# Residual rows kept in HBM, expert outputs added by DMA, one attention position without softmax, a ring of 8 experts

## What was changed

- b, d and e no longer hold X. b and e stream x in groups through a ring of 3 groups, b stores it to a new array x2; d streams tiles of x2 and stores them to x3, which e reads.
- c scales each output row by its weight (the table of slots now holds token and weight) and adds it by indirect DMA into x2 (even tiles) or into y2 (odd tiles). y2 is filled with zeros in b, on SyncE's queue ahead of c's weights. d loads a tile of x2 and one of y2 and adds them on GpSimd; its gathers and weighted adds on VectorE are gone.
- In c the row ids are loaded by SyncE 8 tiles ahead and the gathered rows have a ring of 4.
- In d the first position of a chunk, which attends to itself only, takes v as its output: no q projection, no scores, no softmax.
- The ring of f's weights has 8 places, all 8 filled during e.

```diff
@@ b, SyncE
             load_x(0)
 ...
-            for g in range(1, GROUPS):
+            for g in range(1, X_GROUPS):          # X_GROUPS = 3
                 load_x(g)
             sp.wait_ge(set_up, SET_UP)
+            sp.wait_ge(pad_ready, 3)
+            sp.dma_start(table.rearrange("(p s) two -> p s two", p=P), empty[:]).then_inc(rows_zeroed, 16)
             sp.dma_start(xs[TOKENS:ROWS, :], zrow[:]).then_inc(rows_zeroed, 16)
+            sp.dma_start(y2[0:TOKENS, :].rearrange("(t p) c -> p t c", p=P),
+                         zrow[:].unsqueeze(1).broadcast_to([P, TILES, C])).then_inc(rows_zeroed, 16)
             for e in range(E1):
                 for k, src in enumerate((w_gate, w_up)):
 ...
             for g in range(GROUPS):
                 sp.wait_ge(xn_ready, g + 1)
                 sp.dma_start(group_rows(xs[0:TOKENS, :], g), xn[:]).then_inc(xn_stored, 16)
+                if g > 0:
+                    store_x(g - 1)
+                    if g - 1 + X_GROUPS < GROUPS:
+                        sp.wait_ge(x_stored, 16 * g)
+                        load_x(g - 1 + X_GROUPS)
@@ c
-                pool.dma_start(ids[:, p, :], table[bass.ds(slot, P), :]).then_inc(ids_loaded[p], 16)
+                sp.dma_start(ids[:, r, :], table[bass.ds(slot, P), :]).then_inc(ids_loaded[r], 16)
-                act.dma_start(ys[bass.ds(ii * (2 * P) + p * P, P), :], y[:, p, :]).then_inc(stored[p], 16)
+                nc.gpsimd.indirect_dma_start((x2, y2)[r % 2], bass.IndirectOffsetOnAxis(ap=ids[:, r, 0:1], axis=0),
+                                             y[:, r % 2, :], None, compute_op=ALU.add).then_inc(added[r % 2], 16)
-                dve.tensor_copy(y[:, p, :], yp[:, p, :]).then_inc(y_ready, 1)
+                weight = ids[:, r, 1:2].bitcast(F32)
+                dve.tensor_scalar(y[:, p, :], yp[:, p, :], weight, None, ALU.mult).then_inc(y_ready, 1)
@@ d
-                    nc.gpsimd.indirect_dma_start(y[:, l % 2, t, :], None, ys, bass.IndirectOffsetOnAxis(
-                        ap=slot_now[:, l, t:t + 1], axis=0)).then_inc(gathered[l % 2], 16)
-                    ins = dve.scalar_tensor_tensor(out=x, in0=y[:, l % 2, t, :], scalar=weight, in1=x,
-                                                   op0=ALU.mult, op1=ALU.add)
+                sp.dma_start(x_tile(ch, l), rows(x2, ch, l)).then_inc(x_loaded[r], 16)
+                sp.dma_start(part[:, r, :], rows(y2, ch, l)).then_inc(x_loaded[r], 16)
+                nc.gpsimd.tensor_tensor(x_tile(ch, l), x_tile(ch, l), part[:, r, :], ALU.add).then_inc(x_summed, 1)
-                    project(n, l, 0, which == "first" and l == 0)
+                    if l > 0:
+                        project(ch, l, 0)
+            def alone(ch, l):
+                dve.tensor_copy(ao[:, l % Q_RING, :], tile_row(v, (ch % 2) * POS + l)).then_inc(ao_ready, 1)
+                sp.dma_start(rows(x3, ch, l), x_tile(ch, l)).then_inc(x_stored[r], 16)
@@ e and f
-RING = 4
-ROWS_RING = 2 * RING
+RING = 8
+Y_RING = 4
+ROWS_RING = 8
+            load_x(0)                              # e: from x3, ahead of the weights
 ...
+            for g in range(1, X_GROUPS):
+                load_x(g)
             for e in range(RING):                  # e: before the first store of xn
                 for dst, src, n in ((wg_ring[:, e, :, :], w_gate, CC), (wu_ring[:, e, :, :], w_up, CC),
                                     (wd_ring[:, e, :, :], w_down, 2)):
```

More of the change, by code:

```diff
@@ L975, in tile_slots @@
                 dve.tensor_copy(tile_expert[:], t_expert[:])
[L977 to L997, removed]
+            PER_TURN = 12
             def group(g, last):
@@ L1049, in first_ffn_experts @@
         w2_loaded = sem("c_w2_loaded")
[L1050 to L1052 removed]
+        ids_loaded = [sem(f"c_ids_loaded{r}") for r in range(UNROLL1)]
+        gathered = [sem(f"c_gathered{r}") for r in range(XG_RING)]
+        added = [sem("c_added0"), sem("c_added1")]
         x_turned = sem("c_x_turned")
@@ L1062, in first_ffn_experts, with number, later, exists @@
         carried = sem("c_carried")
-        N = 2 * PAIRS1
         def turns(eng, tile):
[L1067 to L1075, removed]
+            for r in range(UNROLL1):
+                tile(0, r)
+            with eng.Fori(1, TURNS1 - 1) as t:
+                for r in range(UNROLL1):
+                    tile(t, r)
+            for r in range(UNROLL1):
+                tile(TURNS1 - 1, r)
+        def number(t, r):
+            return t * UNROLL1 + r
+        def later(t, r, k):
+            return t + (r + k) // UNROLL1, (r + k) % UNROLL1
+        def exists(t, r):
+            return not isinstance(t, int) or 0 <= t < TURNS1
+        def least(t, r, k):
+            return not isinstance(t, int) or number(t, r) >= k
         block = ctx.enter_context(nc.Block())
@@ L1088, in _ @@
             sp.dma_start(w_p[:], w_qkv.rearrange("(c p) o -> p c o", p=P)).then_inc(qkv_loaded, 16)
+            with sp.Fori(1, TURNS1) as t:
+                for r in range(UNROLL1):
+                    load_ids(t, r)
         @block.gpsimd
         def _(pool):
[L1092 to L1096, removed]
-                pool.dma_start(ids[:, p, :], table[bass.ds(slot, P), :]).then_inc(ids_loaded[p], 16)
@@ L1113, in _, with turn_x @@
             turns(pool, tile)
+            for k in range(XG_RING):
+                add(*later(TURNS1 - 1, UNROLL1 - XG_RING, k), 2 * TILES1 - XG_RING + k)
+            for p in range(2):
+                pool.wait_ge(added[p], 16 * (TILES1 // 2))
         @block.tensor
         def _(pe):
[L1117 to L1122, removed]
+            def turn_x(t, r):
+                n = number(t, r)
+                pe.wait_ge(gathered[r % XG_RING], (t * (UNROLL1 // XG_RING) + r // XG_RING + 1) * 16)
+                if least(t, r, 2):
+                    pe.wait_ge(xgT_ready, n - 1)
@@ L1148, in down, with tile @@
                 ins.then_inc(y_full, 1)
-            def tile(ii, p, which):
-                first = which == "first" and p == 0
-                before = (ii if p else ii - 1, 1 - p)
-                e = load_expert(ii, p)
-                if not first:
+            def tile(t, r):
+                n, p = number(t, r), r % 2
+                before, after = later(t, r, -1), later(t, r, 1)
+                e = load_expert(t, r)
+                if least(t, r, 1):
                     e_before = load_expert(*before)
-                pe.wait_ge(xgT_ready, ii * 2 + p + 1)
-                if which != "first":
-                    pe.wait_ge(h_ready, ii * 2 + p - 1)
+                pe.wait_ge(xgT_ready, n + 1)
+                if least(t, r, 2):
+                    pe.wait_ge(h_ready, n - 1)
                 for c in range(CC):
@@ L1164, in tile @@
                                     start=(c == 0), stop=(c == CC - 1))
-                    if c == 1 and not first:
-                        turn_h(*before, which == "first")
+                    if c == 1 and least(t, r, 1):
+                        turn_h(*before)
                 ins.then_inc(up_full, 1)
-                if not (which == "last" and p == 1):
-                    turn_x(ii + 1 if p else ii, 1 - p, first)
-                if not first:
-                    if which == "first":
+                if exists(*after):
+                    turn_x(*after)
@@ L1172, in tile @@
+                if least(t, r, 1):
+                    if not least(t, r, 2):
                         pe.wait_ge(w2_loaded, 16 * E1)
-                    down(*before, which == "first", e_before)
-            turn_x(0, 0, True)
+                    down(*before, e_before)
+            turn_x(0, 0)
             pe.wait_ge(w13_loaded, 16 * 2 * E1)
             turns(pe, tile)
-            turn_h(PAIRS1 - 1, 1, False)
-            down(PAIRS1 - 1, 1, False, load_expert(PAIRS1 - 1, 1))
+            final = TURNS1 - 1, UNROLL1 - 1
@@ L1195, in tile @@
-            def tile(ii, p, which):
-                act.wait_ge(up_full, ii * 2 + p + 1)
-                if which != "first":
-                    act.wait_ge(h_ready, ii * 2 + p - 1)
-                nc.scalar.activation(sil[:, p, :], up[:, p, 0:H1], ACT.Silu).then_inc(sil_ready, 1)
-                if not (which == "last" and p == 1):
-                    take_x(ii + 1 if p else ii, 1 - p, which == "first" and p == 0)
-                if which != "first":
-                    store(ii - 1, p)
@@ L1207, in _ @@
+            take_x(0, 0)
             turns(act, tile)
-            for p in range(2):
-                store(PAIRS1 - 1, p)
-            for p in range(2):
-                act.wait_ge(stored[p], 16 * PAIRS1)
         @block.vector
         def _(dve):
-            def take_y(ii, p, start):
-                dve.wait_ge(y_full, ii * 2 + p + 1)
-                if not start:
-                    dve.wait_ge(stored[p], ii * 16)
-                dve.tensor_copy(y[:, p, :], yp[:, p, :]).then_inc(y_ready, 1)
@@ new lines, in take_h, with tile @@
+            def take_h(t, r):
```

(145 more changed lines are left out.)

495 lines of the change are left out of this document (270 added, 225 removed).

## What the kernel has to compute

```python
def _L0_ffn_ref(x, ...):                     # 8 experts, top 2
    ew, ei = jax.lax.top_k(xf @ gate_w.T, 2); ew = jax.nn.softmax(ew, axis=-1)
    routed = jnp.einsum('te,ted->td', comb, expert_out)   # comb: ew at ei
    return (routed + sgate * shared).reshape(Bb, Tt, Cc)
def _L1_attn_ref(x, weight_qkv, weight_out): # l = 8 positions, n = 512 columns
    attn = jnp.einsum('lnhd,mnhd->nhlm', q, k)
    attn = jax.nn.softmax(jnp.where(causal, attn, -jnp.inf), axis=-1)
    out = jnp.einsum('nhlm,mnhd->lnhd', attn, v).reshape(l, n, e)
    return jnp.einsum('lne,fe->lnf', out, weight_out)
x = x + _L0_attn_ref(_layernorm(x), ...)
x = x + _L0_ffn_ref(_layernorm(x), ...)
x = x + _L1_attn_ref(_layernorm(x), ...)
x = x + _L1_ffn_ref(_layernorm(x), ...)      # 64 experts of 512x192, top 6 of 4 sets
```

## Baseline

| what | value |
|---|---|
| time, median of 3 runs | 2945.09 us (2942.98 to 2951.48) |
| the profiled execution: its time / its span | 2950.36 us / 2948.7 us |
| PE busy | 2576.4 us, 87% |
| PE weight load / VectorE busy | 1439.2 us, 49% / 1414.0 us, 48% |
| ScalarE / GpSimd busy | 722.1 us, 24% / 888.1 us, 30% |
| DMA moved | 235.58 MB, mean 80 GB/s |
| mean granted TensorE clock | 0.93 of full speed |

### Profiler output for the unedited kernel

The page is one execution under the profiler, slowest core; times in us unless marked ns, Lnnn a source line. Parts: engine busy times, 40 slices in busy tenths (PEclk is TensorE's granted clock), DMA queues, the critical chain, the costliest instruction groups (busy, mean ns, idle before and its releaser), DMA issues. The chain is left out here.

```text
span 2948.7 us, 36295 instructions
## 1 busy us (share of the span) xinstructions
PE 2576.4 (87%) x11153; PEld 1439.2 (49%) x11154; DVE 1414.0 (48%) x2869; ACT 722.1 (24%) x1413; POOL 888.1 (30%) x1230
## 2 busy tenths in 40 slices
PE   7999999985899995899998899999779994788886
PEld 4666666643455452444444344444334541566654
DVE  5666666661223222122222698898846763122221
ACT  4555445541111110111111212222122220111110
POOL 1121122110121111232332454251007777344443
PEclk9999999996899998899999899999878977898998
DMA  2000000008201000422222211010032111699996
GB/s 100 1 29 28 28 28 28 14 15 283 51 15 25 18 14 4 171 89 89 93 89 93 72 43 43 22 43 8 0 119 61 61 61 31 166 256 240 250 250 163
DMA packets 116822, 235.58 MB, mean 80 GB/s; under 512 B 26000, under 2 KB 35344, under 8 KB 116752
## 3 DMA queue, kind: packets, MB, share of 16 engines
q10 hardware_dynamic: 34368, 89.67, 9.8%
q0 software_dynamic: 32640, 62.60, 9.0%
q1 hardware_dynamic: 49744, 82.45, 8.7%
HBM read 167.62 MB, written 67.03 MB: 80 GB/s over the span
## 5 line engine op out<-in xcount | busy, mean ns | idle before, releaser
L1390 PE MATMUL d_qkv_p<-w_p,d_xnT 128*128 128x512 f32 x768 | 346.9, 596 | 3.2 <-ACT d_xnT L1449 3.2
L1162 PE MATMUL c_up<-w,c_xgT 128*128 x576 | 274.0, 599 | 1.6 <-ACT c_xgT L1188 1.6
L409 ACT ACTIVATE a_w<-a_sc,a_shift 128x256 f32<-128x256 f32 (+3 forms) x512 | 229.0, 534 | 145.2 <-PE a_sc L322 142.4
L797 PE MATMUL b_up<-b_xnT,w_p 128*128 128x512 f32 x512 | 242.0, 636 | 23.6 <-DVE b_hT L1008 23.6
L1390 PEld LDWEIGHTS d_qkv_p<-w_p,d_xnT 128*128 128x128 f32 x768 | 142.1, 191 | 159.7 <-issue 156.0
L1797 POOL DMA_INDIRECT table<-e_token_now,e_slot_now x192 | 196.2, 1022 | 60.3 <-issue 60.1
L252 POOL TENSOR_TENSOR a_carrier<-a_shift 128x1 f32<-128x1 f32 x128 | 41.3, 323 | 518.8 <-ACT a_w L409 518.8
L797 PEld LDWEIGHTS b_up<-b_xnT,w_p 128*128 128x128 f32 x512 | 104.3, 206 | 155.1 <-issue 130.7
L1162 PEld LDWEIGHTS c_up<-w,c_xgT 128*128 128x128 f32 x576 | 105.1, 193 | 107.2 <-issue 107.2
L1407 PE MATMUL d_op<-d_wo,d_aoT 128*128 128x512 f32 x256 | 123.7, 629 | 38.3 <-ACT d_aoT L1467 38.3
L2213 PE MATMUL f_up<-wg_ring,f_xgT 128*96 128x192 f32 x512 | 105.8, 354 | 45.8 <-DMA wd_ring<-in_w_down_dram 44.1
(11 more groups left out here) (289 smaller groups left out, 4965.5 us busy)
## 6 DMA issues: line engine op xcount, KB each, us to landing
wg_ring<-in_w_gate_dram ACTq DMA_DIRECT2D x60, 384.0 KB, 5.0
wu_ring<-in_w_up_dram ACTq DMA_DIRECT2D x60, 384.0 KB, 6.4
wd_ring<-in_w_down_dram ACTq DMA_DIRECT2D x60, 384.0 KB, 7.5
expert_rows<-c_y ACTq DMA_DIRECT2D x72, 256.0 KB, 2.0
x<-a_xt SPq DMA_DIRECT2D x8, 1024.0 KB, 4.3
X<-x SPq DMA_DIRECT2D x8, 1024.0 KB, 14.8
rows<-b_xn SPq DMA_DIRECT2D x8, 1024.0 KB, 7.0
rows<-e_xn SPq DMA_DIRECT2D x8, 1024.0 KB, 4.2
```

The lines of the kernel that those rows point to most:

```text
L409: nc.scalar.activation(w[:, s % W_RING, r, P * kc:SEQ], sc[:, r, P * kc:SEQ], ACT.Relu, bias=shift[:], scale=ATTN_SCALE).then_inc(sc_taken, 1)
L797: ins = pe.matmul(up[:, 2 * (f % 2) + k, :], w[:, c, P * f:P * (f + 1)], xnT[:, c, :], start=(c == 0), stop=(c == CC - 1))
L1162: ins = pe.matmul(up[:, p, :], xgT[:, p, P * c:P * (c + 1)], w13[:, bass.ds(e * CC + c, 1), :].rearrange("p a f -> p (a f)"), start=(c == ...
L1390: ins = pe.matmul(qkv_p[:, j, :], xnT[:, l % 2, P * c:P * (c + 1)], w_p[:, c, C * j:C * (j + 1)], start=(c == 0), stop=(c == CC - 1))
```

## Timing with the edit

New time over old: 1.0105, so slower.

The changed kernel takes 2974.64 us (median of 4 runs, 2971.85 to 2980.38) against 2944.82 us (4 runs) for the kernel before: ratio 1.0105, 95% interval 1.0089 to 1.0122. That is 30 us slower, where 2941 us was forecast.

A forecast was written before the change was run, and what follows sets the result against it. TensorE bounds most of d, weight transfers f, and SyncE's queue ahead of the first store the starts of b and e. Terms +10 - 3 + 20 + 5 + 6 - 14 - 8 - 20 = -4 us gave 2941 us, range 2905 to 2975.

The forecast's parts named there:

- b's start (+10 forecast): Start of b: the queue ahead of the first store loses 5 MB of x, gains 8 MB of zeros; +10 us.
- a way to a slower result: In b, the 8 MB of zeros, written in rows of 2 KB, run at 200 GB/s instead of 350.
- e's start (+20 forecast): Start of e: 7.9 MB of x and experts ahead of the first store, 22 us, part hidden, then GpSimd's scatters; +20 us.
- f (-20 forecast, -7.5 measured): In f, bound by weight transfers: four experts (4.7 MB) fewer to load there give 18 to 20 us; -20 us.
- its way to the slow side: f gives back only 10 us because its adds set the pace; with zeros at 200 GB/s, about 2968 us.
- d (-22 forecast, of which 5 came): In d: -14 us from four q projections leaving a full TensorE, -8 us from weighted adds leaving VectorE.
- four q projections at 14 us: In d, four q projections leave a TensorE that is full, about 3.4 us per projection; -14 us.
- The other term: In d, VectorE loses the weighted adds and TensorE's scattered waits for it shrink; -8 us.
- b to c (-3 forecast, -17.8 measured): The end of b loses some index arithmetic; -3 us.
- c and the ways between stages: c keeps TensorE's pace, its adds off that path; last adds before d +6 us, reading x3 before e +5 us.
- c to d: Between c and d, the last adds must land; +6 us.
- d to e: Reading x3 ahead of the weights that end a 10.20 us wait, with the store before it; +5 us.

## Afterwards

### Why the prediction was wrong

The forecast was 2941 us, a sum of -4 us; measured was +30 us, at the very top of the range of 2905 to 2975 us, and on the other side of no change. The mechanism that makes the kernel slower was seen, and the gains that should have paid for it did not come: d was forecast to win 22 us and won 5, f was forecast to win 20 us and won 7.5. A stretch between b and c that got 15 us shorter than forecast hid part of the miss, and that was luck.

**Main cause.** The change puts two large transfers on SyncE's queue ahead of a small store that VectorE has to wait for: 8.4 MB of zeros in b, and the weights of four more experts (4.7 MB) in e. That store must have landed before VectorE may overwrite the tile of normalised rows. VectorE waits 45.69 us in b and 32.22 us in e (24.11 and 8.18 before); PE, the matmul engine, stands 37.4 us with it in b (23.6 before) and is busy about half of the wait in e. With the zeros moved behind the store the ratio of the time to that of the kernel before falls from 1.0105 to 1.0031, with the experts moved from 1.0105 to 1.0044, with both moved to 0.9955, and the kernel is then faster than before. The Trainium skill, page "DMA: Bandwidth & Descriptors", section "Queues, rings and completion order", says that each DMA engine takes descriptors of one queue in ring order; by that rule the store is taken up only after all that was queued ahead, and the traces agree: taking 4.7 MB from ahead of it ended the wait 14 us sooner, taking 8.4 MB 21 us.

**b's start (+10 forecast).** Right: the wait ends 12.9 us later. The forecast named, as a way to a slower result, that the zeros might run at 200 GB/s; they ran at 410 GB/s.

**e's start (+20 forecast): right in kind, too small.** Of 22 us of transfers at 352 GB/s a part was to hide. Little hid: the queue moved 293 GB/s there, at which 7.9 MB take 27 us (an estimate), and the wait ended 24.8 us later. GpSimd's chain of scatters starts behind it, its first 26.6 us and its last 29.0 us later than before, and f began 28.1 us later counted from e's start. With four experts' weights taken from ahead of the store the wait ended 14.4 us sooner and f began 14.6 us sooner.

**f (-20 forecast, -7.5 measured): a step that failed.** It said that f is bound by its weights, since the DMA share was 1.00, so that four experts fewer to load would give 18 to 20 us. In the trace of before PE did wait for weights in f, but for gathered rows too (groups on PE, idle time at the end):

```profile
L2213 PE MATMUL f_up<-wg_ring,f_xgT 128*96 128x192 f32 x512 | 105.8, 354 | 45.8 <-DMA wd_ring<-in_w_down_dram 44.1 <-ACT f_xgT L2246 1.3 <-issue 0.2
L2182 PE MATMUL f_xp<-ident,f_xg 96*128 96x96 f32 x256 | 41.2, 285 | 18.6 <-DMA f_xg<-rows,f_ids 18.4
```

The ring of 8 does take PE's wait for weights away (37.4 us with the ring back at 4 places, none with 8), and the wait for rows takes its place: f took 422.8 us with 4 places and 421.5 us with 8, so the ring gives about 1 us, up to 3 us in another pair of runs. Behind the weights stood a second limit of nearly the same height, the chain of adds into one output array, 6.3 us a turn (6.4 before), with the gathers issued behind it. With the adds going by turns into two arrays, in a kernel that leaves out joining them, f took 366.7 us, 55 us less, at the same bytes. The forecast had this as its way to the slow side and gave f 10 us there; the ring gives 1 to 3. What made f the other 4 to 6 us shorter stays open.

**d (-22 forecast, of which 5 came): the other step that failed, and the larger miss.** It priced four q projections at 14 us because PE was full in most windows. The row it read gives 11 us (8 of 57 matmuls in 20 us are 2.8 us, not 3.4); measured, PE's busy time for projections fell by 15.6 us (346.9 to 331.3). So the saving of work was real, but d is only 5 us shorter (462.4 to 457.3 us from its first to its last transpose of x). From one wait for the last position's output to the next it is 126.6 us before (1898.33 to 2024.96) and 125.9 us after (1892.47 to 2018.33): a chunk ends with positions 5 to 7, where VectorE is busy 19.1 to 19.6 of 20 us, and the projection of position 0 stands ahead of PE's wait for position 7's output, so what PE saves there it waits out. That is read from the traces; no run put the projection back. The other term, 8 us from shorter waits of PE, did not come at all: PE's waits for the attention's outputs grew from 38.3 to 43.6 us. VectorE's saved adds (48.0 us) turned into waits for the exponentials (27.7 us in d before, 77.2 us after), which ScalarE takes only after copying k and v of the next position. With them taken earlier for four positions d was 9.2 us shorter.

**b to c (-3 forecast, -17.8 measured).** A hole in which nothing ran, before c's first load of row ids, was in the trace of before and was not read. It made the miss smaller. What closed it stays open; issuing these loads from GpSimd again did not bring it back.

**c and the ways between stages** came as forecast in size: c's matmul stretch is 2 us shorter with the adds in it, c to d costs 7 us (+6), d to e 6 us (+5). From c to d the reason was in part another than the landing of the last adds:

```profile
1629.75 1.09 PE L1490 MATMUL d_xp<-ident,d_xn 128*128 128x128 f32 x4 [22.70 <-DMA d_wo<-in_w_out_dram]
```

PE waits there for the output projection's weights, which SyncE issues behind eight loads of d's tiles; the first normalised tile was ready at 1625.8 us, 4 us sooner, and before (15.79 us of wait) it was that tile which came last. It is the same fault in a third place, seen in the trace and not tried.

### What to carry to other kernels

List what stands in each DMA queue ahead of every transfer that an engine waits for: a bulk transfer that nobody needs soon (a fill, a prefetch for a later stage) belongs behind it, even if it is cheap by bytes. Before a wait is counted as a gain, look for the next limit of the same loop: an add that waits for the landing of the one before has a turn time of its own (landing plus reissue), and it has to be set beside the turn time of the loads. Work taken off an engine ahead of the last wait of a loop can turn into a longer wait, as PE's and VectorE's did in d; look for that wait before the work is counted as time.

### What the hardware showed that was not expected

- Indirect adds of 96 rows of 2 KB into one array landed 5.4 us after their issue (median) one at a time. With up to two in flight, into two arrays, they took 8.6 and 8.2 us each, and yet f ran 55 us shorter: throughput rose from 247 to 268 GB/s while each transfer got slower.
- A DMA share of 0.91 with PE waiting for DMA did not mean that bytes were the limit: with the adds in two arrays the same bytes moved at 268 GB/s instead of 247.
- A fill of 8.4 MB from SBUF into HBM moved 410 GB/s; the loads of weights behind it on the same queue moved 349 GB/s.
- Before, all engines and the DMA stood still for 21 us (1152 to 1173 us) between b and c; in the changed kernel SyncE's first load of ids comes 6.8 us after the last store of b was issued (1162.32 to 1169.11 us).
